# Fill matmuls at the beginnings and ends of phases, and a split made from PSUM in self attention

## The chip, the cores and the metric

The kernel runs on one core of one Trainium2 chip. The metric is the device time of the whole program in microseconds, lower is better. The engines are named as the profile names them: PE (TensorE, matmuls), PEld (its weight load), DVE (VectorE), ACT (ScalarE), POOL (GpSimd), SP (SyncE, which issues the DMAs). The clock of PE has two levels here, 1.2 and 2.4 GHz; the profile shows the granted clock of a stretch as a share of the upper one, so that 0.50 is the lower level and 1.00 the upper.

## The reference

A sequence of four layers over `x`, 32 sequences of 64 tokens, 256 wide, all in fp32. Shortened, with the heads' splitting, the scales and the masks only named:

```python
x = gated_layer(x, ctx, mask, L0)   # phases 0 and 1
x = memory_layer(x, ctx, L1)        # phase 2
x = expert_layer(x, ctx, mask, L2)  # phases 3, 4 and 5
x = gated_layer(x, ctx, mask, L3)   # phases 6 and 7

def gated_layer(x, media, mask, w):
    q, (k, v) = layernorm(x) @ Wq * scale, split(media @ Wkv)      # 16 heads of 64
    x = x + tanh(attn_gate) * (softmax(mask(q @ k.T)) @ v) @ Wo
    return x + tanh(ff_gate) * gelu(layernorm(x) @ W1) @ W2        # 1024 hidden

def expert_layer(h, enc, mask, w):
    vm = expert_mask(token_type_ids)                               # per token
    y = rms_norm(h)
    q, k, v = split(where(vm, y @ v_qkv, y @ l_qkv))               # 16 heads of 16
    q, k = rotary(q), rotary(k)
    c = softmax(causal(q @ k.T / 4)) @ v
    h = h + where(vm, c @ v_dense, c @ l_dense)                    # self attention
    h = h + (softmax(cq @ ck.T) @ cv) @ cdense                     # cross attention
    m = rms_norm(h)
    return h + where(vm, swiglu_v(m), swiglu_l(m))                 # 688 hidden
```

`memory_layer` is one attention over projected memory, a sigmoid gate, and an RMS norm.

## The kernel before

`x` stays in SBUF, 2048 tokens. The program has a setup and eight phases: gated attention, feed-forward, memory gate, self attention, cross attention, experts, gated attention, feed-forward. Between two phases, `end_phase` puts a barrier over all engines. In the profiled execution the phases open at about 20, 237, 337, 421, 633, 770, 992 and 1205 us.

Each phase works on blocks of 256 tokens (`BLK`, two tiles of 128, `BT = 2`), eight of them (`NB = 8`). For every engine `sweep` writes a `head` (the first block's start), a loop of seven `step`s and a `tail` (the last block's rest). The order on each engine is written by hand; engines wait for each other through semaphores. Class `Ring` hands the eight PSUM banks from job to job: `full_of(job)` counts fillings, `empty_of(job)` counts evacuations.

fp32 products are made as three matmuls in a reduced type, high x high, high x low and low x high (`three`, L416 to L421). So each moving or stationary operand is held as a high part and a low part.

A block's rows go this way. DVE takes statistics (`Norm.stats`, L300), POOL inverts the root, DVE normalises (L332; in self attention once for each of the two experts, L337 and L338, with `vm` and `not_vm`), and PE transposes (`Turned.transpose`, L371) into a PSUM bank. Then ACT copies the bank with the gain into `y` (`Turned.scale`, L384) and frees the bank. In most phases the high part `xh` is made by ACT from `y` (L394) and the low part `xl` by DVE (L402). In self attention DVE makes both: `Turned.split` casts `y` to `xh` (L410) and subtracts to get `xl` (L412), for each of the two jobs `xv` and `xo` (the rows of the one expert and of the other); PE's first projection `project_qk` waits for both halves (`split_done`).

Softmax runs per tile of 128 tokens: DVE takes the top and subtracts it (`less_top`, L454 and L459, counted in `less_done`), ACT takes the exponential (L464), DVE sums and inverts (L468, L470), POOL divides (L474), PE transposes the probabilities (`turn_probabilities`, L486), ACT copies them (L495), and PE multiplies with the values (`weigh`). The output's parts are `oh` and `ol`, and `project_out` follows.

In the loop of cross attention there is already a helper `keep_clock` (L1895): 8, 3 and 4 matmuls a step of the 128x128 bf16 identity against the causal table, broadcast to 512 columns, into a PSUM bank that is written afresh before it is read. Their result is not used.

Of the kernel before, what the change touches and what calls it, by code (L numbers as in the profile page):

```python
# [32 lines left out]
P = 128  # L33
# [4 lines left out]
DC = D // P  # L38
# [376 lines left out]

def three(pe, out, stationary, moving, start, stop):  # L416

    (sh, sl), (mh, ml) = stationary, moving
    pe.matmul(out, sh, mh, start=start, stop=False)  # L419
    pe.matmul(out, sh, ml, start=False, stop=False)  # L420
    return pe.matmul(out, sl, mh, start=False, stop=stop)  # L421


def pe_wait_free(pe, ring, job, t):

    if not (first(t) and ring.free(job, 0) == 0):
        pe.wait_ge(ring.empty_of(job), ring.free(job, t))

# [226 lines left out]
def gated_attention(core, n, gate):  # L655
# [35 lines left out]
    with nc.Block() as block:  # L691
# [72 lines left out]
        def _(pe):  # L764
# [255 lines left out]
def feed_forward(core, n, gate, last):  # L1020
# [20 lines left out]
    with nc.Block() as block:  # L1041
# [31 lines left out]
        def _(pe):  # L1073
# [23 lines left out]
            def head():  # L1097
                turned.transpose(pe, 0)
                up(0)
# [368 lines left out]
def self_attention(core, n):  # L1468
# [6 lines left out]
    y = place("y", [P, XC, BLK])  # L1475
# [14 lines left out]
    turned = Turned(core, n, norm, ring_x, ["xv", "xo"], y, xh, xl, f"g{n}", None)  # L1490
# [6 lines left out]
    with nc.Block() as block:  # L1497
# [26 lines left out]
        def _(pe):  # L1524
            def project_qk(t, k):
                job = f"qk{k}"
                if k == 0:
                    pe.wait_ge(turned.split_done, 2 * t + 2)
                pe_wait_free(pe, ring1, job, t)
                for c in range(XC):  # L1530
                    done = three(pe, psum[:, ring1.bank(job), :], [p[:, c, tile(k)] for p in (xh, xl)],
# [67 lines left out]
            def head():  # L1599
                turn_rows(0)  # L1600
                for k in range(BT):
                    project_qk(0, k)
                turn_qk(0, 0)
# [4 lines left out]
                score(0, 1)  # L1608
                turn_rows(1)

# [17 lines left out]
            def tail():  # L1628
                for k in range(BT):
# [16 lines left out]
        def _(act):  # L1646
# [23 lines left out]
            def head():  # L1670
                turned.scale(act, 0)
# [5 lines left out]
                turned.scale(act, 1)  # L1677
                soft.exp(act, 0, 1)

            def step(u):  # L1680
# [9 lines left out]
                turned.scale(act, u + 1)  # L1690
# [10 lines left out]
        def _(dve):  # L1701
# [27 lines left out]
            def head():  # L1729
                norm.stats(dve, 0)  # L1730
                norm.normalise(dve, 0)
                turned.split(dve, 0)
# [9 lines left out]
                turned.split(dve, 1)  # L1742
# [3 lines left out]
            def step(u):  # L1746
# [10 lines left out]
                turned.split(dve, u + 1)  # L1757
# [12 lines left out]
def cross_attention(core, n):  # L1770
# [31 lines left out]
    with nc.Block() as block:  # L1802
# [28 lines left out]
        def _(pe):  # L1831
# [60 lines left out]
            def keep_clock(bank, n):  # L1892

                for _ in range(n):
                    pe.matmul(psum[:, bank, :], core.ident_b[:, :], wide(core.causal[:, :], 1, 8), start=True, stop=True)  # L1895

# [7 lines left out]
            def head():  # L1904
                project_keys(0)
                turn_rows(0)
                project_queries(0)
                score(0, 0)
                score(0, 1)
                project_values(0, 0)  # L1910
                turn_rows(1)
                project_values(0, 1)
                project_keys(1)

            def step(u):
                pe.wait_ge(soft.less_done, BT * u - BT + 1)
                keep_clock(0, 8)
                project_queries(u)
                keep_clock(1, 3)
# [5 lines left out]
                keep_clock(ring_x.bank("xt"), 4)  # L1925
# [8 lines left out]
            def tail():  # L1934
                for k in range(BT):
# [142 lines left out]
def experts(core, n):  # L2078
# [21 lines left out]
    with nc.Block() as block:  # L2100
# [22 lines left out]
        def _(pe):  # L2123
# [23 lines left out]
            def head():  # L2147
                turned.transpose(pe, 0)
                up(0)
# [160 lines left out]
```

## Time and profile before

| | us |
|---|---|
| median of the runs | 1305.09 |
| the runs | 1304.43, 1305.09, 1309.4 |
| the profiled execution | 1309.81 |
| its span, first to last instruction | 1308.0 |
| PE busy | 1166.6 (89%) |
| PE's weight loads | 1031.1 (79%) |
| DVE busy | 781.1 (60%) |
| ACT busy | 541.1 (41%) |
| POOL busy | 435.0 (33%) |
| mean granted clock of PE | 0.948 |

The profile shows one execution. Its own time is 1309.81 us, 4.7 us above the median of the runs. Shares are averages over eight phases of different make, so a stage is read from its own stretch of the timeline. A matmul counts as busy for as long as it runs, at either level of the clock. The names in a row read output, arrow, inputs; names with `p_` are the phase's own buffers, `psum` is a bank, `cols` holds the identity and the gains.

### The profile page before, as it was taken

How to read it: one execution, taken by the hardware profiler on the slowest of the kernel's cores; microseconds unless marked ns; L12 is line 12 of the kernel's file. 1: busy time of each engine (PE TensorE's matmuls, PEld its weight loads, DVE VectorE, ACT ScalarE, POOL GpSimd, SP SyncE). 2: the span in 40 equal slices, each digit the busy share in tenths (PEclk: the TensorE clock that was granted, in tenths of full speed). 3: DMA queues.
4: the chain of work that ended last, by engine and by line, in shares of the span. 5: the costliest groups of instructions: out<-in, count | busy, mean ns of one | idle time of the engine just before them, and what ended most of it. 6: DMA issues, size and time to landing. Idle time of an engine off the chain costs nothing. (4 is left out here: it accounts for less than half of the span.)

```text
span 1308.0 us, 33700 instructions
## 1 busy us (share of the span) xinstructions
PE 1166.6 (89%) x13049; PEld 1031.1 (79%) x13049; DVE 781.1 (60%) x1524; ACT 541.1 (41%) x1067; POOL 435.0 (33%) x591
## 2 busy tenths in 40 slices
PE   4999999799896788887699859999997999997998
PEld 3899998799785566665455559999996899996998
DVE  5554554566487578878488854455443645544665
ACT  3655655222342345454366631111112666563322
POOL 4443332111254232433356623333332532431000
PEclk7999999899898799999699969999999999999899
DMA  6131121000000000000111100000000311311000
GB/s 217 43 81 40 40 74 38 9 8 5 25 31 12 2 3 3 2 3 0 34 34 34 34 14 13 12 12 24 12 12 9 82 40 40 80 40 33 17 24 25
DMA packets 47928, 41.13 MB, mean 31 GB/s; under 512 B 3400, under 2 KB 41488, under 8 KB 47760
## 3 DMA queue, kind: packets, MB, share of 16 engines
q1 hardware_dynamic: 47648, 40.52, 11.0%
q8 instruction: 27, 0.44, 0.1%
q14 instruction: 13, 0.11, 0.0%
q10 hardware_dynamic: 240, 0.06, 0.0%
HBM read 21.69 MB, written 2.10 MB: 18 GB/s over the span
## 5 line engine op out<-in xcount | busy, mean ns | idle before, releaser
L419 PE MATMUL psum<-p_xh,w_h 128*128 128x256 f32 (+2 forms) x912 | 262.9, 288 | 16.0 <-DVE p_xl L402 7.4
L420 PE MATMUL psum<-p_xl,w_h 128*128 128x256 f32 (+2 forms) x912 | 259.8, 285 | 0.0
L421 PE MATMUL psum<-p_xh,w_l 128*128 128x256 f32 (+2 forms) x912 | 259.8, 285 | 0.0
L474 POOL TENSOR_TENSOR p_e<-p_e,p_inverse 128x1024 f32<-128x1024 f32 x64 | 122.3, 1911 | 255.0 <-DVE p_inverse L470 255.0
L419 PEld LDWEIGHTS psum<-p_xh,w_h 128*128 128x128 f32 (+2 forms) x912 | 173.0, 190 | 20.4 <-DVE p_xl L412 8.1
L420 PEld LDWEIGHTS psum<-p_xl,w_h 128*128 128x128 f32 (+2 forms) x912 | 172.9, 190 | 0.6
L421 PEld LDWEIGHTS psum<-p_xh,w_l 128*128 128x128 f32 (+2 forms) x912 | 172.8, 189 | 0.0
L454 DVE TENSOR_REDUCE p_top<-psum 128x16 f32<-128x1024 f32 x64 | 78.0, 1218 | 137.0 <-PE psum L820 127.1
L419 PE MATMUL psum<-w_h,p_hid_h 128*128 128x256 f32 (+1 forms) x352 | 110.7, 315 | 0.0
L420 PE MATMUL psum<-w_l,p_hid_h 128*128 128x256 f32 (+1 forms) x352 | 108.8, 309 | 0.0
L421 PE MATMUL psum<-w_h,p_hid_l 128*128 128x256 f32 (+1 forms) x352 | 108.7, 309 | 0.0
L495 ACT ACTIVATE p_pt<-psum 128x512 f32<-128x512 f32 x128 | 70.8, 595 | 86.7 <-PE psum L486 86.7
L419 PE MATMUL psum<-w_h,p_oh 128*128 128x256 f32 (+1 forms) x304 | 96.1, 316 | 0.8 <-DVE p_ol L508 0.8
L384 ACT ACTIVATE p_y<-psum,cols 128x256 f32<-128x256 f32 x154 | 69.1, 515 | 64.1 <-PE psum L371 63.0
L420 PE MATMUL psum<-w_l,p_oh 128*128 128x256 f32 (+1 forms) x304 | 90.7, 298 | 0.0
L421 PE MATMUL psum<-w_h,p_ol 128*128 128x256 f32 (+1 forms) x304 | 90.6, 298 | 0.0
L2169 ACT ACTIVATE p_silu<-psum 114x256 f32<-114x256 f32 (+1 forms) x48 | 18.5, 386 | 173.2 <-PE psum L421 173.2
L1117 ACT ACTIVATE p_hid<-psum 128x512 f32<-128x512 f32 x64 | 38.3, 599 | 124.8 <-PE psum L421 124.8
L486 PE MATMUL psum<-cols,p_e 128*128 128x128 f32 x512 | 75.0, 290 | 15.9 <-POOL p_e L474 6.7
L486 PEld LDWEIGHTS psum<-cols,p_e 128*128 128x128 f32 x512 | 58.9, 147 | 35.2 <-issue 10.0
L459 DVE TENSOR_TENSOR p_e<-psum,p_top 128x1024 f32<-128x1024 f32 x64 | 78.4, 1225 | 8.9 <-DVE p_top L454 2.4
L468 DVE TENSOR_REDUCE p_total<-p_e 128x16 f32<-128x1024 f32 x64 | 77.5, 1211 | 5.9 <-ACT p_e L464 5.7
(198 smaller groups left out, 2832.4 us busy)
## 6 DMA issues: line engine op xcount, KB each, us to landing
p_vals<-p_staged SPq DMA_DIRECT2D x64, 256.0 KB, 3.9
w_raw<-in_w SPq DMA_DIRECT2D x24, 256.0 KB, 3.6
w_raw<-in_w SPq DMA_DIRECT2D x8, 536.0 KB, 3.6
w_raw<-in_w SPq DMA_DIRECT2D x8, 384.0 KB, 3.3
raw_w<-in_w SPq DMA_DIRECT2D x4, 512.0 KB, 7.3
out<-x SPq DMA_DIRECT2D x8, 256.0 KB, 2.1
x<-in_x SPq DMA_DIRECT2D x1, 1792.0 KB, 13.5
raw_w<-in_w SPq DMA_DIRECT2D x1, 1024.0 KB, 15.5
```

Source lines behind the costliest of these rows:

```text
L384: done = act.activation(self.y[:, j * DC + ch, :], c.psum[:, self.ring.bank(job), ch * BLK:(ch + 1) * BLK], ACT.Identity, bias=bias, scale ...
L419: pe.matmul(out, sh, mh, start=start, stop=False)
L420: pe.matmul(out, sh, ml, start=False, stop=False)
L421: return pe.matmul(out, sl, mh, start=False, stop=stop)
L454: dve.tensor_reduce(self.top[:, k, :], self.scores(k), AX.X, ALU.max).then_inc(self.top_done, 1)
L459: dve.tensor_tensor(self.e[:, k], self.scores(k), wide(self.top[:, k, :], 2, SEQ), ALU.subtract)\
L468: dve.tensor_reduce(self.total[:, k, :], self.e[:, k], AX.X, ALU.add).then_inc(self.total_done, 1)
L474: pool.tensor_tensor(self.e[:, k], self.e[:, k], wide(self.inverse[:, k, :], 2, SEQ), ALU.mult)\
L486: done = pe.transpose(core.psum[:, ring.bank(job), q * P:(q + 1) * P], soft.e[:, k, 2 * pair:2 * pair + 2, :], core.col("ident"))
L495: act.activation(pt[:, k, 4 * i:4 * i + 4, :], core.psum[:, ring.bank(job), :], ACT.Copy)\
L1117: act.activation(hid[:, 2 * i:2 * i + 2, :], psum[:, ring.bank(job), :], ACT.Gelu).then_inc(ring.empty_of(job), 1)
L2169: act.activation(silu[0:size, f % 2, :], psum[0:size, ring_g.bank(job), 0:BLK], ACT.Silu).then_inc(silu_done, 1)
```

## The change

It has two parts.

First, `keep_clock` becomes a function of the module and is called in heads and tails of all phases but the memory gate, 181 more matmuls of 128x128 against 512 bf16 columns. In heads they go to bank 7, in the tail of gated attention to bank 0, in the tails of self and cross attention to bank 3. Gated attention: 3 ahead of the transposes and 9 behind them, 5 and 5 around the first `weigh` of the tail. Feed-forward and experts: 10 ahead of the first transposes and 8 behind. Self attention: 12, 3, 6, 6 and 6 in the head, 14 in the tail. Cross attention: 8, 8, 6 and 6 in the head, 8 in the tail. In the three kinds of tails a wait for `less_done` (bank 0 to 3 read) is added ahead of the fills. The 8, 3 and 4 of the cross loop stay.

Second, self attention uses `Halved` for `Turned`. ACT writes `xh` straight from the transposed bank, with the gain, into the reduced type (`high_of_bank`, in place of `scale`). DVE makes `xl` in one instruction per half job as bank times gain minus `xh` (`low_of_bank`, in place of `split`), and now DVE frees the bank. `y` is dropped. `project_qk` waits for `xv` ahead of its first three-matmul groups and for `xo` only ahead of the third.

```diff
+class Halved(Turned):
+    def high_of_bank(self, act, t):
...
+            for ch in range(DC):
+                done = act.activation(self.xh[:, j * DC + ch, :], c.psum[:, self.ring.bank(job), ch * BLK:(ch + 1) * BLK], ACT.Copy,
+                                      scale=c.col(self.gain)[:, ch:ch + 1])
+            done.then_inc(self.high_done, 1)
+    def low_of_bank(self, dve, t):
...
+            for ch in range(DC):
+                done = dve.scalar_tensor_tensor(self.xl[:, j * DC + ch, :], c.psum[:, self.ring.bank(job), ch * BLK:(ch + 1) * BLK],
+                                                c.col(self.gain)[:, ch:ch + 1], f32(self.xh[:, j * DC + ch, :]),
+                                                ALU.mult, ALU.subtract)
+            done.then_inc(self.ring.empty_of(job), 1)
...
+def keep_clock(pe, core, bank, n):
+    for _ in range(n):
+        pe.matmul(core.psum[:, bank, :], core.ident_b[:, :], wide(core.causal[:, :], 1, 8), start=True, stop=True)
...
 # gated attention, PE
             def head():
                 project_keys(0, 0)
                 project_keys(0, 1)
+                keep_clock(pe, core, 7, 3)
                 turned.transpose(pe, 0)
+                keep_clock(pe, core, 7, 9)
                 project_queries(0, 0)
...
             def tail():
                 turn_probabilities(pe, core, soft, ring2, NB - 1, 0)
+                pe.wait_ge(soft.less_done, BT * NB)
+                keep_clock(pe, core, 0, 5)
                 weigh(NB - 1, 0)
+                keep_clock(pe, core, 0, 5)
                 turn_probabilities(pe, core, soft, ring2, NB - 1, 1)
...
 # feed-forward and experts, PE
             def head():
+                keep_clock(pe, core, 7, 10)
                 turned.transpose(pe, 0)
+                keep_clock(pe, core, 7, 8)
                 up(0)
...
 # self attention
-                if k == 0:
-                    pe.wait_ge(turned.split_done, 2 * t + 2)
                 pe_wait_free(pe, ring1, job, t)
                 for c in range(XC):
+                    if k == 0 and c % DC == 0:
+                        rows = "xv" if c == 0 else "xo"
+                        pe.wait_ge(ring_x.empty_of(rows), ring_x.drained(rows, t))
...
             def head():
+                keep_clock(pe, core, 7, 12)
                 turn_rows(0)
+                keep_clock(pe, core, 7, 3)
                 for k in range(BT):
                     project_qk(0, k)
+                keep_clock(pe, core, 7, 6)
                 turn_qk(0, 0)
...
                 score(0, 1)
+                keep_clock(pe, core, 7, 6)
                 turn_rows(1)
+                keep_clock(pe, core, 7, 6)
...
             def tail():
+                pe.wait_ge(soft.less_done, BT * NB)
+                keep_clock(pe, core, 3, 14)
                 for k in range(BT):
                     turn_probabilities(pe, core, soft, ring2, NB - 1, k)
...
-                turned.scale(act, u + 1)
+                turned.high_of_bank(act, u + 1)
...
-                turned.split(dve, u + 1)
+                turned.low_of_bank(dve, u + 1)
...
 # cross attention, PE
             def head():
                 project_keys(0)
+                keep_clock(pe, core, 7, 8)
                 turn_rows(0)
+                keep_clock(pe, core, 7, 8)
                 project_queries(0)
...
                 project_values(0, 0)
+                keep_clock(pe, core, 7, 6)
                 turn_rows(1)
                 project_values(0, 1)
+                keep_clock(pe, core, 7, 6)
                 project_keys(1)
...
             def tail():
+                pe.wait_ge(soft.less_done, BT * NB)
+                keep_clock(pe, core, 3, 8)
```

How the instructions stand on PE at the beginning of the second feed-forward, before (a row with an x and a number stands for so many in a row; L371 is the transpose, L419 to L421 are the first projection):

```order
L691 UNCONDITIONAL_BRANCH
L1072 UNCONDITIONAL_BRANCH
L371 MATMUL psum<-cols,p_xn 128x128 x4
L419 MATMUL psum<-p_xh,w_h 128x256
L420 MATMUL psum<-p_xl,w_h 128x256
L421 MATMUL psum<-p_xh,w_l 128x256
```

And now, where L459 is `keep_clock` and the other lines have shifted by 26 and more:

```order
L723 UNCONDITIONAL_BRANCH
L1109 UNCONDITIONAL_BRANCH
L459 MATMUL psum<-causal,ident_b 128x512 x10
L371 MATMUL psum<-cols,p_xn 128x128 x4
L459 MATMUL psum<-causal,ident_b 128x512 x8
L445 MATMUL psum<-p_xh,w_h 128x256
L446 MATMUL psum<-p_xl,w_h 128x256
L447 MATMUL psum<-p_xh,w_l 128x256
```

Ten fills stand between the barrier and the transposes, eight between the transposes and the projection.

On DVE, near the end of one loop step of self attention, before:

```order
L454 TENSOR_REDUCE p_top<-psum 128x16
L459 TENSOR_TENSOR p_e<-psum,p_top 128x1024
L410 CAST p_xh<-p_y 128x512
L412 TENSOR_TENSOR p_xl<-p_y,p_xh 128x512
L410 CAST p_xh<-p_y 128x512
L412 TENSOR_TENSOR p_xl<-p_y,p_xh 128x512
L468 TENSOR_REDUCE p_total<-p_e 128x16
L470 RECIPROCAL p_inverse<-p_total 128x16
```

And now, with L486, L491, L500 and L502 for what was L454, L459, L468 and L470:

```order
L486 TENSOR_REDUCE p_top<-psum 128x16
L491 TENSOR_TENSOR p_e<-psum,p_top 128x1024
L436 SCALAR_TENSOR_TENSOR p_xl<-psum,cols,p_xh 128x256 x4
L500 TENSOR_REDUCE p_total<-p_e 128x16
L502 RECIPROCAL p_inverse<-p_total 128x16
```

Two casts and two subtractions of 512 columns have become four instructions of 256 columns that read the bank; they stand at the same place, ahead of the softmax's sums. Nothing moved on POOL and SP, and on ACT the four copies into `y` have become four into `xh`.

## Rows read from the trace of the kernel before

**Rows 1.** The page, busy tenths in 40 slices: granted clock of PE
```profile
PEclk7999999899898799999699969999999999999899
```

**Rows 2.** Low-clock stretches: start:end length, busy PE PEld DVE ACT POOL, clock, DMA, GB/s
```profile
15.10:32.20 17.10, 9.58 (x42) 8.92 (x43) 11.00 (x18) 4.27 (x9) 6.98 (x11) 0.50 0.46 160
223.30:230.10 6.80, 5.87 (x73) 5.68 (x76) 1.29 (x2) 1.74 (x4) 0.00 (x0) 0.50 0.00 0
237.00:247.20 10.20, 5.13 (x23) 4.73 (x24) 5.06 (x17) 2.90 (x4) 2.60 (x6) 0.50 0.03 8
417.90:434.90 17.00, 6.35 (x18) 5.04 (x19) 6.17 (x17) 1.68 (x4) 3.45 (x9) 0.50 0.01 3
445.20:458.80 13.60, 9.80 (x55) 7.46 (x54) 10.04 (x15) 4.23 (x8) 3.33 (x2) 0.75 0.01 1
619.30:629.50 10.20, 8.73 (x87) 6.67 (x86) 1.81 (x5) 3.16 (x6) 1.90 (x1) 0.50 0.01 2
632.90:646.60 13.70, 8.32 (x34) 4.68 (x35) 5.53 (x14) 5.48 (x13) 8.04 (x13) 0.50 0.13 40
650.00:656.80 6.80, 5.82 (x18) 3.49 (x18) 5.38 (x11) 3.31 (x8) 2.62 (x2) 0.50 0.00 0
759.20:766.00 6.80, 4.49 (x45) 3.82 (x48) 2.13 (x4) 2.39 (x4) 1.90 (x1) 0.50 0.00 0
769.40:783.10 13.70, 6.49 (x29) 6.09 (x30) 6.94 (x22) 2.96 (x5) 2.66 (x9) 0.50 0.11 31
998.10:1001.60 3.50, 3.06 (x14) 3.07 (x15) 2.30 (x8) 0.73 (x3) 1.87 (x4) 0.51 0.03 7
1206.40:1216.60 10.20, 6.29 (x28) 5.89 (x29) 4.69 (x13) 2.90 (x4) 1.59 (x4) 0.50 0.00 0
sum 129.60, PE 79.93 PEld 65.54 DVE 62.35 ACT 35.75 POOL 36.95; mean PE 6.66 PEld 5.46 DVE 5.20 ACT 2.98 POOL 3.08
```

**Rows 3.** Timeline, heads: start, busy, engine, line, op [idle before, releaser]
```profile
421.48 0.75 DVE L300 BATCH_NORM_STATS2 bn<-x 128x6 f32<-128x256 f32 x2 [0.96 <-PEq L212]
...
426.22 1.97 PE L371 MATMUL psum<-cols,p_xn 128*128 128x128 f32 x8 [11.47 <-DVE p_xn L338]
...
1205.05 0.75 DVE L300 BATCH_NORM_STATS2 bn<-x 128x6 f32<-128x256 f32 x2 [0.98 <-PEq L212]
...
1208.01 1.11 PE L371 MATMUL psum<-cols,p_xn 128*128 128x128 f32 x4 [4.74 <-DVE p_xn L332]
...
1211.43 0.58 PE L419 MATMUL psum<-p_xh,w_h 128*128 128x256 f32 x1 [2.30 <-DVE p_xl L412]
```

**Rows 4.** Timeline, PE: fills in the cross loop at either clock
```profile
653.41 3.58 PE L1895 MATMUL psum<-causal,ident_b 128*128 128x512 bf16 x8
...
668.83 1.90 PE L1895 MATMUL psum<-causal,ident_b 128*128 128x512 bf16 x8
```

**Rows 5.** Windows as in rows 2: ahead of a fall, ahead of a rise
```profile
1202.90:1206.40 3.50, 0.37 (x4) 0.17 (x2) 1.81 (x6) 0.00 (x0) 0.28 (x2) 0.99 0.00 0
762.60:766.00 3.40, 3.40 (x41) 2.70 (x43) 0.00 (x0) 2.39 (x4) 0.09 (x1) 0.50 0.00 0
```

**Rows 6.** Timeline, PE: tails of self and cross attention
```profile
618.94 1.29 PE L486 MATMUL psum<-cols,p_e 128*128 128x128 f32 x6 [4.71 <-POOL p_e L474]
...
761.51 3.81 PE L486 MATMUL psum<-cols,p_e 128*128 128x128 f32 x16 [3.54 <-DVE x L2038]
```

**Rows 7.** Timeline, PE and DVE: one loop step of self attention
```profile
569.77 0.49 PE L419 MATMUL psum<-w_h,p_xh 128*128 128x512 f32 x1 [1.38 <-DVE p_xl L412]
...
573.17 1.09 PE L486 MATMUL psum<-cols,p_e 128*128 128x128 f32 x8 [0.34 <-POOL p_e L474]
...
567.43 0.42 DVE L410 CAST p_xh<-p_y 128x512 fp32r<-128x512 f32 x1
...
569.56 1.21 DVE L468 TENSOR_REDUCE p_total<-p_e 128x16 f32<-128x1024 f32 x1
...
571.14 0.88 DVE L1455 SCALAR_TENSOR_TENSOR x<-psum,not_vm,x 128x256 f32 x2
```

More of the change, by code:

```diff
@@ L413, in split @@
                .then_inc(self.split_done, 1)
+class Halved(Turned):
+    def high_of_bank(self, act, t):
+        c = self.core
+        for j, job in enumerate(self.jobs):
+            act.wait_ge(self.ring.full_of(job), self.ring.filled(job, t))
+            if not first(t):
+                act.wait_ge(self.ring.empty_of(job), self.ring.drained(job, t - 1))
+            for ch in range(DC):
[3 more added lines that the diff above has]
+    def low_of_bank(self, dve, t):
+        c, n = self.core, len(self.jobs)
+        for j, job in enumerate(self.jobs):
+            dve.wait_ge(self.high_done, n * t + j + 1)
+            for ch in range(DC):
[3 more added lines that the diff above has]
+            done.then_inc(self.ring.empty_of(job), 1)
 def three(pe, out, stationary, moving, start, stop):
@@ L1474, in self_attention @@
     xn = place("xn", [P, BT, 2, D])
-    y = place("y", [P, XC, BLK])
     xh, xl = (place(s, [P, XC, BLK], F32R) for s in ("xh", "xl"))
@@ L1489, in self_attention @@
     norm = Norm(core, n, "experts", "eps6", xn, ring_x, "xo")
-    turned = Turned(core, n, norm, ring_x, ["xv", "xo"], y, xh, xl, f"g{n}", None)
+    turned = Halved(core, n, norm, ring_x, ["xv", "xo"], None, xh, xl, f"g{n}", None)
     soft = Softmax(core, n, place, ring2, ["pt01", "pt11"])
@@ L1670, in head @@
             def head():
-                turned.scale(act, 0)
+                turned.high_of_bank(act, 0)
                 act.wait_ge(cleared, 1)
@@ L1676, in head @@
                 soft.exp(act, 0, 0)
-                turned.scale(act, 1)
+                turned.high_of_bank(act, 1)
                 soft.exp(act, 0, 1)
@@ L1731, in head @@
                 norm.normalise(dve, 0)
-                turned.split(dve, 0)
+                turned.low_of_bank(dve, 0)
                 for k in range(BT):
@@ L1741, in head @@
                 soft.less_top(dve, 0, 1)
-                turned.split(dve, 1)
+                turned.low_of_bank(dve, 1)
                 for k in range(BT):
@@ L1890, in project_out @@
                 done.then_inc(ring2.full_of("cd"), 1)
-            def keep_clock(bank, n):
-                for _ in range(n):
-                    pe.matmul(psum[:, bank, :], core.ident_b[:, :], wide(core.causal[:, :], 1, 8), start=True, stop=True)
             def turn_rows(t):
@@ L1916, in step @@
                 pe.wait_ge(soft.less_done, BT * u - BT + 1)
-                keep_clock(0, 8)
+                keep_clock(pe, core, 0, 8)
                 project_queries(u)
-                keep_clock(1, 3)
+                keep_clock(pe, core, 1, 3)
                 score(u, 0)
@@ L1924, in step @@
                 pe.wait_ge(ring_k.empty_of("k0"), ring_k.drained("k0", u))
-                keep_clock(ring_x.bank("xt"), 4)
+                keep_clock(pe, core, ring_x.bank("xt"), 4)
                 weigh(u - 1, 0)
@@ L2147, in head @@
             def head():
+                keep_clock(pe, core, 7, 10)
                 turned.transpose(pe, 0)
+                keep_clock(pe, core, 7, 8)
                 up(0)
```

## The prediction

> **What bounds the kernel now.** I read the page's clock line first. The granted clock of TensorE is under nine tenths in 8 of the 40 slices [rows 1]. I then asked for exactly the stretches in which it is low. Outside the memory gate and two cross steps they are the beginnings and ends of phases, 129.6 us of the span, all at the lower level of 1.2 GHz (a clock of 0.50; one of the stretches is half low) [rows 2]. In them PE is busy for 79.9 us. The reader should look at the PE busy column beside the length: where the two are close (223.3, 619.3, 998.1), work runs at half speed; where PE is busy half the time (237.0, 417.9, 769.4), a chain through DVE, POOL and ACT fills the rest, and clock buys nothing there.
>
> The feed-forward head shows the pattern. The phase opens at 1205.05; PE waits for normalised rows until 1208.01, transposes for 1.11 us at the low level, waits 2.30 us for ACT and DVE, and then projects without a pause at the low level until 1216.6 [rows 2, 3].
>
> In the loop of self attention the clock is full. There PE waits 1.38 us per step for `xl`, and 3 us later 0.34 us for POOL's division [rows 7]. So this step is a ring DVE, POOL, PE, not PE alone.
>
> **The fills, their price.** The change adds 181 matmuls `keep_clock` (128 x 128 stationary, 512 bf16 columns): 22 in each gated attention, 18 in each feed-forward and in the experts, 47 in self, 36 in cross attention. The same instruction already stands in the cross loop: 8 of them took 1.90 us at the full clock and 3.58 us at the low one [rows 4], 0.24 and 0.45 us each. All 181 would be 43 or 81 us of PE. PE takes its instructions in order, so a fill is free only in time in which PE would have waited; past that, all that is queued behind it moves.
>
> What hides them: ahead of the first transposes of a feed-forward block stand 10, for a wait of 1208.01 - 1205.05 = 3.0 us [rows 3]. At the full clock they take 2.4 us, at the low one 4.5 us. The clock stays up for the first 1.3 us after the phase opens (until 1206.4) [rows 2, 3], so I count 5 or 6 fast ones and the rest slow: 1.3 + 4.5 x 0.45 = 3.3 us, a push of 0.3 us, which I round away. The 8 behind the transposes lie in a wait of 2.30 us [rows 3]: 1.9 us if the clock is up by then, 3.6 us if not. The 14 ahead of self attention's end lie in a wait of 4.71 us (3.4 us of fills), the 8 ahead of cross attention's in 3.54 us (1.9 us) [rows 6]. The 12 ahead of self attention's first rows start when the phase opens, at 421.48, and have until 426.22 [rows 3]: 5.4 us at the low clock against 4.7 us. The new waits on `less_done` cost nothing: the work that they wait for lies before the division on which PE waits anyway.
>
> **Does the fill lift the clock?** Before the clock fell at 1206.4, PE had been busy for 0.37 us of 3.50 us [rows 5]. Before it rose at 766.0, PE had been busy for the whole 3.40 us [rows 2, 5]; at 1216.6 it had been at work since 1211.43 [rows 2, 3]; and at 656.8 most of the work before the rise had been fills, from 653.41 on [rows 2, 4]. With the fills PE is at work from the opening of a phase, about 6.4 us earlier than 1211.43. So I expect the rise about as much earlier, ahead of the first projection.
>
> The 3.40 us before the rise at 766.0 are transposes, which last from 761.51 to 765.32 [rows 6], and then the small matmuls of `weigh`; so here transposes helped to raise the clock. The Trainium skill says otherwise ("TensorE: Matmul & The Clock Gate", Part 4: PE-mode transpose): a transpose does not count as busy PE for the gate. By that rule the heads, where fills stand on both sides of transposes, would gain nothing; the row speaks against it here, and I keep it as a rival.
>
> **The sum, stage by stage.** Work that ran at the low level gets back 1 - 1.90 / 3.58 = 0.47 of its time [rows 4]; I write r for it. All busy times are from [rows 2], transposes from [rows 3].
>
> - Feed-forward, second: (6.29 - 1.11) r = 2.4. First: (5.13 - 1.1) r = 1.9, less 0.5 for fills that start at the low level (clock down at 237.0, at the opening): 1.4.
> - Experts: (6.49 - 1.97) r = 2.1.
> - Second gated attention, head: 3.06 r = 1.4.
> - First gated attention, end: 5.87 r = 2.7, of which I take 2.5 (ACT and DVE stand between). Head: 9.58 us are busy; keys and transposes stand ahead of most fills, so I count a little over half, 5.5 us: 2.6, less a push of 1.4 because the 3 and 9 fills come while the clock is low (12 x 0.45 = 5.4 us, three quarters of it in waits): 1.2.
> - Self attention, head: (6.35 - 1.97) r = 2.1; its transposes at full speed 0.9; a projection that may start after the first half of `xl`, 1.1 (half of the 2.13 us of the split [rows 7]); in 445.2 to 458.8 half of the time is low with PE busy, 6.8 r = 3.2, of which 2.4 because the first step then waits for POOL. Together 6.5.
> - Self attention, end: 8.73 r = 4.1 if the clock holds. PE still waits over a microsecond for the division even with 14 fills, so I take less than half, 1.8.
> - Cross attention, head: 8.32 + 5.82 us, less 3.58 us that are fills already, times r is 5.0; DVE is busy for 5.38 of the 6.80 us of the second part, so I take 3.5. End: 4.49 r = 2.1, halved for ACT's four evacuations: 1.0.
>
> That is 23.8 us.
>
> **The split of self attention** (7 steps; the head is counted above). Now ACT writes `y`, and DVE makes `xh` and `xl`, twice each: 569.56 - 567.43 = 2.13 us [rows 7]. After it ACT writes `xh` straight from PSUM, with the same four instructions, and DVE makes `xl` from PSUM in four SCALAR_TENSOR_TENSOR of 128x256. Two of that form with a PSUM operand took 0.88 us [rows 7], four 1.76 us: DVE gets back 0.37 us. I bound this by 0 (such an instruction might cost more with an f32r result) and 0.6 us. PE no longer waits for the second half of `xl`, so its 1.38 us go; but it comes to the division that much sooner, and POOL starts only after DVE's sums. So the 1.38 us come back as a wait there, and a step gains what DVE gains: 0.4 us, 7 steps 2.8 us. The ring's banks are now freed by DVE instead of ACT, over a microsecond later; the next transposes into them are a step away, and the scores in bank 0 wait behind the projection: no cost.
>
> **Total.** 23.8 + 2.8 = 26.6 us. The profiled execution took 1309.81 us (span 1308.0 and 1.8 outside it); the median of the runs is 1305.09. Its low stretches lie by chance worse than the median's. I take the middle of 1309.8 and 1305.1, 1307.4, and get 1281.
>
> **The rivals.**
>
> 1. *The clock rises, the chains hold the end.* Only places where PE works without a pause behind the fills gain: feed-forward, experts, the second attention's head and the first one's end, 1.4 + 2.4 + 2.1 + 1.4 + 2.5 = 9.8, and the steps 2.8: 12.6 us, **1295**. For it: DVE is busy for 62 of the 130 us [rows 2]. Against it: the first projections of self attention are a PE run as well.
> 2. *Transposes do not count* (the mechanism weighed above). The heads gain nothing, and the fills behind the transposes run low: 8 x 0.45 = 3.6 us in 2.3 us of wait, 1.3 us lost in each of three heads, and some 3 us in attention and cross. Left are the ends and the second attention's head (2.5 + 1.8 + 1.0 + 1.4 = 6.7) and the steps, 2.8: net about 2.6 us, **1305**. Against it: the rise after transposes at 766.0 [rows 5, 6].
> 3. *Slower: the fills do not lift the clock and push what stands behind them.* Places: 10 + 8 in the feed-forwards and the experts (4.5 in 3.0 us, 3.6 in 2.3 us, about 8 us in three heads), 6 and 6 in self attention where PE has no wait (5.4 us), attention and cross about 6 us. 19 - 2.8 = 16 us, **1323**. It decides where fewer than about four in ten of the heads rise before their projections. Against it: the rise at 656.8, at the end of eight such fills.
> 4. *The change does less than it says:* the clock still falls in the ends, where I booked half; 5 us less, 1286, inside the forecast.
>
> **How the numbers follow.** Forecast 0.65; rival 1 0.22 (a quarter of it within 0.5% of no change); rival 2 0.06; rival 3 0.03; more than forecast 0.04. The most that clock can give is 79.9 r = 37.6 us, with the steps 40 us: 1267. The range reaches from near that to rival 1: 1269 to 1296. 0.5%, 6.5 us, is about what a measurement of this kernel can tell from no change. Faster by more: 0.65 + 0.17 + 0.04 = 0.86; within: 0.05 + 0.06 = 0.11; slower 0.03.
>
> **What would show it.** In the profile after: a clock of 1.00 within 4 us of the opening of feed-forward, experts and self attention; the projections there at full speed from the first; PE's wait before the first transposes gone in favour of fills, with the transposes not over 0.5 us later than now from the phase's opening; in the self step no wait for `xl`, a wait of about 1.3 us for POOL, and a period about 0.4 us shorter. I am wrong if the rise comes after the projections have begun, or if heads have full clock and the phases are no shorter.

## The result, and the profile after

The changed kernel takes 1284.67 us (four runs, 1282.29 to 1286.81) against 1306.57 us before (four runs, 1304.43 to 1309.4). The ratio is 0.9825, with a 95% interval of 0.9803 to 0.9846. The forecast was 1281 us with a range of 1269 to 1296. The profiled execution took 1286.81 us, 23.0 us less than the one of before; by the medians the gain is 21.9 us.

The page of the changed kernel, its first lines and the granted clock of PE in 40 slices, against [rows 1]:

```profile
span 1285.0 us, 34069 instructions
...
PE 1187.6 (92%) x13230; PEld 1031.6 (80%) x13230; DVE 775.9 (60%) x1524; ACT 539.4 (42%) x1067; POOL 434.3 (34%) x591
...
PEclk8999999999899999999899999999999999999999
```

Three slices are under nine tenths, eight were. The mean clock rose from 0.948 to 0.983. PE is busy for 21 us more although the span is 23 us shorter, since the fills count as busy.

Windows of the changed kernel at the places of [rows 2] (start:end, length, busy time of PE, PEld, DVE, ACT and POOL, clock, DMA share, GB/s):

```profile
15.60:25.80 10.20, 5.62 (x21) 4.29 (x22) 5.66 (x10) 1.30 (x3) 2.36 (x7) 0.50 0.71 249
219.90:226.70 6.80, 5.99 (x141) 4.53 (x143) 1.29 (x2) 2.22 (x4) 0.00 (x0) 1.00 0.01 3
233.60:243.80 10.20, 8.99 (x59) 6.41 (x58) 6.03 (x19) 3.50 (x5) 2.60 (x6) 1.00 0.06 15
415.00:421.80 6.80, 2.81 (x7) 1.04 (x8) 2.52 (x12) 0.00 (x0) 2.68 (x9) 0.50 0.03 7
601.40:611.40 10.00, 6.69 (x96) 4.11 (x95) 5.70 (x12) 2.95 (x6) 3.80 (x2) 1.00 0.00 0
616.30:619.80 3.50, 3.16 (x11) 2.01 (x12) 2.02 (x6) 2.14 (x6) 1.75 (x5) 0.51 0.53 156
633.40:636.80 3.40, 3.40 (x13) 2.12 (x12) 1.75 (x4) 2.20 (x6) 2.19 (x1) 0.50 0.00 0
650.50:653.90 3.40, 3.40 (x11) 1.38 (x11) 3.33 (x5) 1.02 (x3) 0.38 (x2) 0.50 0.00 0
749.90:763.60 13.70, 10.12 (x68) 7.50 (x69) 7.57 (x24) 3.23 (x6) 2.85 (x10) 1.00 0.11 31
971.30:974.70 3.40, 3.40 (x14) 2.21 (x14) 1.00 (x4) 0.07 (x1) 1.64 (x4) 0.50 0.25 80
1183.50:1193.70 10.20, 8.99 (x64) 7.01 (x63) 5.98 (x16) 4.10 (x6) 1.68 (x4) 1.00 0.01 2
```

The clock is up throughout the heads of both feed-forwards (233.6, 1183.5) and of the experts (749.9), and in the ends of the first attention (219.9) and of self attention (601.4). It is still down at the start of the first attention (15.6), for 6.8 us around the opening of self attention, for three times 3.4 us in the head of cross attention (616.3, 633.4, 650.5), and for 3.4 us in that of the second gated attention.

The head of the second feed-forward, timeline of PE (start, busy, operation, idle time before it and what ended it), against the last three of [rows 3]:

```profile
1182.24 2.32 PE L459 MATMUL psum<-causal,ident_b 128*128 128x512 bf16 x10 [1.77 <-PEq L212]
1185.20 0.66 PE L371 MATMUL psum<-cols,p_xn 128*128 128x128 f32 x4 [0.64 <-DVE p_xn L332]
1185.70 1.89 PE L459 MATMUL psum<-causal,ident_b 128*128 128x512 bf16 x8
1188.16 0.39 PE L445 MATMUL psum<-p_xh,w_h 128*128 128x256 f32 x1 [0.57 <-DVE p_xl L412]
```

All 18 fills of this head run at the full clock and lie in waits. The transposes start 2.96 us after the phase's opening, as before (1208.01 - 1205.05), and the projection runs at the full clock from its first matmul.

Where the 23.0 us lie is best seen by blocks. I take each phase from the end of the phase before, and mark the first write of DVE to `x` in each of its eight blocks; "first" is the time to the first mark, "steps" from the first to the seventh, "end" from the seventh to the phase's last instruction. All in us, of the two profiled executions; "booked" is what the prediction put there.

| phase | first, before | after | steps, before | after | end, before | after | gain | booked |
|---|---|---|---|---|---|---|---|---|
| gated attention (with setup) | 71.15 | 70.42 | 148.13 | 148.05 | 16.77 | 14.22 | 3.4 | 3.7 |
| feed-forward | 20.91 | 18.86 | 68.08 | 70.52 | 11.84 | 12.18 | -0.7 | 1.4 |
| memory gate | 25.37 | 25.52 | 50.81 | 50.81 | 7.69 | 7.68 | -0.1 | 0 |
| self attention | 58.93 | 51.69 | 137.29 | 133.82 | 15.36 | 12.18 | 13.9 | 11.1 |
| cross attention | 39.34 | 37.59 | 88.99 | 88.92 | 8.74 | 7.46 | 3.1 | 4.5 |
| experts | 35.64 | 33.18 | 157.54 | 157.53 | 29.00 | 29.03 | 2.4 | 2.1 |
| gated attention | 50.25 | 49.41 | 148.25 | 148.23 | 14.20 | 14.20 | 0.9 | 1.4 |
| feed-forward | 21.43 | 18.66 | 68.07 | 70.29 | 14.18 | 14.51 | 0.2 | 2.4 |

Such a difference of two profiles holds chance too: the first block of the memory gate, which no kernel here edits, took 23.5 us with 3.4 us at the low level in one profile and 27.0 us with 10.2 us in another.

The heads of the feed-forwards gained 2.05 and 2.77 us, more than booked. Their loops then gave 2.4 and 2.2 us back, and their ends another 0.3 each. The marks show it. DVE's writes to `x` in the second feed-forward, before and then after:

```profile
1237.08 0.75 DVE L1134 SCALAR_TENSOR_TENSOR x<-psum,gates,x 128x512 f32 x1 [2.19 <-PE psum L421]
...
1248.42 0.75 DVE L1134 SCALAR_TENSOR_TENSOR x<-psum,gates,x 128x512 f32 x1 [2.18 <-PE psum L421]
```

```profile
1211.69 0.75 DVE L1173 SCALAR_TENSOR_TENSOR x<-psum,gates,x 128x512 f32 x1 [2.38 <-PE psum L447]
...
1223.44 0.75 DVE L1173 SCALAR_TENSOR_TENSOR x<-psum,gates,x 128x512 f32 x1 [2.38 <-PE psum L447]
```

A step took 11.34 us and takes 11.75 us (the first step of the second loop 11.54). No instruction was added to it, PE waits for nothing in it, and the clock is 1.00 in both. PE's matmuls simply follow each other more slowly. PE in the loop, before and then after:

```profile
1239.79 0.28 PE L419 MATMUL psum<-p_xh,w_h 128*128 128x256 f32 x1
...
1240.47 0.28 PE L419 MATMUL psum<-p_xh,w_h 128*128 128x256 f32 x1
```

```profile
1227.70 0.28 PE L445 MATMUL psum<-p_xh,w_h 128*128 128x256 f32 x1
...
1228.41 0.28 PE L445 MATMUL psum<-p_xh,w_h 128*128 128x256 f32 x1
```

From the first row of a pair to the second PE starts six matmuls: 0.68 / 6 = 0.113 us each before, 0.71 / 6 = 0.118 us each after. I call these the fast and the slow rhythm below.

In the loop step of self attention the wait for `xl` is gone (the projection at 556.84 has no idle time before it) and has come back at POOL. PE and then DVE in one step of the changed kernel, against [rows 7]:

```profile
556.84 0.50 PE L445 MATMUL psum<-w_h,p_xh 128*128 128x512 f32 x1
...
561.09 1.09 PE L518 MATMUL psum<-cols,p_e 128*128 128x128 f32 x8 [1.19 <-POOL p_e L506]
```

```profile
555.92 1.65 DVE L436 SCALAR_TENSOR_TENSOR p_xl<-psum,cols,p_xh 128x256 fp32r<-128x256 f32 x4
557.48 1.21 DVE L500 TENSOR_REDUCE p_total<-p_e 128x16 f32<-128x1024 f32 x1
```

From the start of the split to the start of the sums it is 557.48 - 555.92 = 1.56 us; it was 2.13. The step came down by just that, from 22.93 to 22.36 us.

### The profile page after: what moved, and what is told of

It is laid out like the page before. It is cut to its first block and busy times, and to the rows that moved or that the text cites. A ratio compares the mean times of both kernels' runs of the same rounds, so it can differ in the third digit from the quotient of the medians.

```text
span 1285.0 us, 34069 instructions
## 1 busy us (share of the span) xinstructions
PE 1187.6 (92%) x13230; PEld 1031.6 (80%) x13230; DVE 775.9 (60%) x1524; ACT 539.4 (42%) x1067; POOL 434.3 (34%) x591
## 5 line engine op out<-in xcount | busy, mean ns | idle before, releaser
L445 PE MATMUL psum<-p_xh,w_h 128*128 128x256 f32 (+2 forms) x912 | 258.4, 283 | 5.1 <-DVE p_xl L412 2.2
L447 PE MATMUL psum<-p_xh,w_l 128*128 128x256 f32 (+2 forms) x912 | 255.9, 281 | 0.0
L446 PE MATMUL psum<-p_xl,w_h 128*128 128x256 f32 (+2 forms) x912 | 255.7, 280 | 0.0
L445 PEld LDWEIGHTS psum<-p_xh,w_h 128*128 128x128 f32 (+2 forms) x912 | 167.8, 184 | 10.1 <-DVE p_xl L412 3.6
L446 PEld LDWEIGHTS psum<-p_xl,w_h 128*128 128x128 f32 (+2 forms) x912 | 167.8, 184 | 0.6
L447 PEld LDWEIGHTS psum<-p_xh,w_l 128*128 128x128 f32 (+2 forms) x912 | 167.9, 184 | 0.0
L486 DVE TENSOR_REDUCE p_top<-psum 128x16 f32<-128x1024 f32 x64 | 77.9, 1217 | 128.7 <-PE psum L852 123.4
L459 PE MATMUL psum<-causal,ident_b 128*128 128x512 bf16 x286 | 79.0, 419 | 12.0 <-PEq L212 12.0
L491 DVE TENSOR_TENSOR p_e<-psum,p_top 128x1024 f32<-128x1024 f32 x64 | 78.3, 1224 | 8.9 <-DVE p_top L486 2.4
L518 PE MATMUL psum<-cols,p_e 128*128 128x128 f32 x512 | 70.6, 279 | 13.8 <-POOL p_e L506 10.1
L518 PEld LDWEIGHTS psum<-cols,p_e 128*128 128x128 f32 x512 | 55.4, 141 | 33.9 <-DVE x L1499 9.7
L500 DVE TENSOR_REDUCE p_total<-p_e 128x16 f32<-128x1024 f32 x64 | 77.4, 1210 | 7.0 <-ACT p_e L496 6.7
```

What stands on the lines that cost most here:

```text
L459: pe.matmul(core.psum[:, bank, :], core.ident_b[:, :], wide(core.causal[:, :], 1, 8), start=True, stop=True)
L486: dve.tensor_reduce(self.top[:, k, :], self.scores(k), AX.X, ALU.max).then_inc(self.top_done, 1)
L491: dve.tensor_tensor(self.e[:, k], self.scores(k), wide(self.top[:, k, :], 2, SEQ), ALU.subtract)\
L500: dve.tensor_reduce(self.total[:, k, :], self.e[:, k], AX.X, ALU.add).then_inc(self.total_done, 1)
L518: done = pe.transpose(core.psum[:, ring.bank(job), q * P:(q + 1) * P], soft.e[:, k, 2 * pair:2 * pair + 2, :], core.col("ident"))
```

## The experiments

Theory, after the result: the fills hold the clock and carry most of the gain, the split the rest; the feed-forward loops' slower rhythm is a second thing, which the fills may or may not cause. Times that are set against each other here were measured together on one chip.

**The split alone.** All 181 fills and the three waits taken out; the split stays.

```diff
-                keep_clock(pe, core, 7, 10)
                 turned.transpose(pe, 0)
-                keep_clock(pe, core, 7, 8)
...
-                pe.wait_ge(soft.less_done, BT * NB)
-                keep_clock(pe, core, 3, 14)
```

> The changed kernel without its 181 fills and without the three waits ahead of the tails; the split of self attention from PSUM stays. Two readings of self attention's gain (13.9 us in the profiles). If the split gives what DVE gets back, a step of self attention comes down from 22.93 to about 22.36 us as with the whole change, the low-clock stretches at the phases' ends are all there again (some 130 us), and the time is 4 to 6 us under that of before. If the step's gain came from the clock and not from the split, a step stays at 22.9 us and the time within 1.5 us of before. A feed-forward's loop step at 11.35 us here (PE takes a 256-column matmul each 113 ns) would fit both the reading that the fills make it 11.75 us and chance; 11.75 us here would speak against the fills.

1301.18 us against 1310.68 before, ratio 0.9937 (0.991 to 0.9963): 9.5 us less where I expected 4 to 6. A step of self attention takes 22.37 us, its first block 54.32 us (58.93 before). The first blocks of cross attention, the experts, the second gated attention and the second feed-forward (21.43 us) are as before, that of the first feed-forward is 1 us longer, and both feed-forward loops run at 11.35 us. So the step's gain is the split's.

The low stretches did not all come back: they make 109 us in this profile, 137 in that of before. The first gated attention is as short as in the changed kernel, without a fill in it: a first block of 70.27 us (71.15 before, 70.42 changed) and an end of 14.2 us (16.77 and 14.22). A window over its end in this profile:

```profile
219.60:226.40 6.80, 4.22 (x119) 3.89 (x123) 1.29 (x2) 2.45 (x5) 0.00 (x0) 1.00 0.03 8
```

The low level that this end showed before (223.3) is thus not there in every execution, and that phase's 3.4 us cannot be put to the fills.

**The fills alone.** The split is made as before.

```diff
-    turned = Halved(core, n, norm, ring_x, ["xv", "xo"], None, xh, xl, f"g{n}", None)
+    turned = Turned(core, n, norm, ring_x, ["xv", "xo"], y, xh, xl, f"g{n}", None)
...
+                if k == 0:
+                    pe.wait_ge(turned.split_done, 2 * t + 2)
```

> The changed kernel with self attention's split as before (y, then xh and xl on DVE); all 181 fills stay. Theory: the fills carry most of the change, 17 to 19 of 22 us; self attention's step goes back to 22.9 us, its first block and its tail keep most of what they gained (first block about 53 us against 58.9 before and 51.7 with the whole change). Rival: self attention's head gained from the earlier start of the projection, so that its first block is back at 56 us or more and the kernel gains only some 12 us.

1294.74 us against 1310.68, ratio 0.9888 (0.9862 to 0.9914), 15.9 us less where I expected 17 to 19. A step of self attention is at 22.92 us again and its first block at 56.20 us, which is the rival's number, though not its total (some 12 us). The end of self attention takes 11.46 us to its last write to `x` and 2.90 us behind it, only 1.0 us less than before, while with the split it was 3.2 us less; with the split alone it was unchanged. Both feed-forward loops are slow, 11.75 us.

**No fills in the feed-forwards**, everything else as changed.

```diff
             def head():
-                keep_clock(pe, core, 7, 10)
                 turned.transpose(pe, 0)
-                keep_clock(pe, core, 7, 8)
                 up(0)
```

> The changed kernel without the 10 and 8 fills in the two feed-forward heads. The head's clock falls again, so the first blocks take 20.9 and 21.4 us (18.9 and 18.7 with fills). In the profile of the changed kernel a loop step of a feed-forward took 11.75 us, in that of before 11.35 us. If the fills (a loop entered at the full clock) make the loop slower, both loops go back to 11.35 us, and the time is within 1 us of the changed kernel's. If the loop's rhythm is a matter of chance or of something else, the steps can be at either and the time is about 4.8 us longer than with the same rhythm.

1289.49 us; the changed kernel beside it took 1286.6. The first blocks are at 20.62 and 21.77 us again. The first loop is fast (11.35), the second begins at 11.54 and then stays at 11.75 us. So a loop can be slow behind a head without fills; the rhythm isn't the fills' alone.

**The changed kernel again**, twice.

> The changed kernel again. If the slower loop step of the feed-forwards (11.75 us) follows from the fills, both loops show 11.75 us in this profile too. If it is chance, one of the loops, or both, show 11.35 us, and the time is 2.8 us shorter for each such loop.

1286.6 us (ratio 0.9826, 0.9801 to 0.9851), both loops slow. The second time:

> The changed kernel once more, to be compared with the kernel with transposes on the same chip. With bf16 fills ahead of the projection 5 of 6 loops of its profiles and those of the kernel without the split ran at 11.75 us from the first step, the sixth from the second on; the same is expected here, and a median of 1284 to 1287 us.

1283.73 us, the first loop fast from its first step on (11.35), the second slow. That is not what I expected, and it decides one point: the same program, with the same fills, can run the loop in either rhythm.

**One fill more at the entry of the loop.**

```diff
                 up(0)
+                keep_clock(pe, core, 7, 1)
```

> The changed kernel with one fill more per feed-forward, at the end of the head, ahead of the loop. In the profiles so far the matmuls of the head (the first projection) came each 118 ns in every kernel at the full clock, and the loop went on at 113 or at 118 ns from its first transposes on. Theory: what PE did just ahead of the loop's first transposes decides on which of the two rhythms it locks; one fill there makes at least one loop 11.35 us a step, 2.8 us less for each loop that changes. Rival: a loop entered from a head at the full clock is slow as such; both loops stay at 11.75 us and the time is 0.4 us longer.

1287.75 us, both loops slow (11.75). So this run's theory failed: one fill at the entry made neither loop fast.

**One fill ahead of the transposes in each step.**

```diff
             def step(u):
+                keep_clock(pe, core, 7, 1)
                 turned.transpose(pe, u)
```

> The changed kernel with one fill (0.22 us at the full clock) ahead of the transposes in every feed-forward loop step. Theory: the rhythm is chosen anew at each step's transposes by what stands ahead of them; with a fill there all steps take the same one, 11.57 us if the fast one (1.3 us less per loop than in the changed kernel) or 11.97 us if the slow one (1.5 us more per loop). Rival: the rhythm is carried over from step to step and a fill does nothing to it; the steps are 11.97 us.

1289.07 us. All steps take 11.98 us, the slow rhythm and the fill on top.

**Transposes in place of the fills** in the heads of the feed-forwards and the experts.

```diff
+def turn_idle(pe, core, bank, n):
+    for i in range(n):
+        pe.transpose(core.psum[:, bank, (i % 4) * P:(i % 4 + 1) * P], core.col("ident"), core.col("ident"))
...
-                keep_clock(pe, core, 7, 10)
+                turn_idle(pe, core, 7, 20)
                 turned.transpose(pe, 0)
-                keep_clock(pe, core, 7, 8)
+                turn_idle(pe, core, 7, 16)
```

> The changed kernel with PE transposes of the fp32 identity in place of the fills in the heads of the feed-forwards and the experts: 20 for 10 fills and 16 for 8 (a transpose took 0.109 us at the full clock, a fill 0.216). PE is busy for as long. Theory: transposes hold and lift the clock as fills do; the first blocks of the feed-forwards stay at 18.7 to 19.0 us and that of the experts at 33.2 us. Rival, the Trainium skill's rule (TensorE: Matmul & The Clock Gate, Part 4: PE-mode transpose) that a transpose does not count as busy for the gate: the clock falls in these heads as in the kernel before, the first blocks are at 20.9 to 21.9 us and 35.7 us, and the time is 7 us longer.

1284.64 us, ratio 0.9823. Windows over the two feed-forward heads of this kernel (columns as above), and PE in the second one:

```profile
233.20:243.40 10.20, 9.06 (x79) 8.58 (x78) 5.99 (x19) 3.96 (x6) 2.61 (x6) 1.00 0.07 18
1179.80:1190.00 10.20, 9.05 (x77) 8.58 (x76) 5.98 (x19) 3.77 (x6) 1.77 (x4) 1.00 0.01 2
```

```profile
1179.26 2.37 PE L465 MATMUL psum<-cols 128*128 128x128 f32 x20 [1.77 <-PEq L212]
1182.23 0.66 PE L371 MATMUL psum<-cols,p_xn 128*128 128x128 f32 x4 [0.59 <-DVE p_xn L332]
1182.72 1.91 PE L465 MATMUL psum<-cols 128*128 128x128 f32 x16
```

With nothing but fp32 transposes on PE from the opening to the projection, the clock is 1.00 in both heads. In the experts' head it was low at first, and rose with only transposes on PE:

```profile
748.40:751.80 3.40, 3.40 (x17) 3.40 (x17) 1.74 (x8) 0.00 (x0) 1.27 (x4) 0.50 0.44 123
751.80:758.00 6.20, 5.08 (x43) 4.61 (x42) 3.68 (x11) 2.85 (x5) 0.56 (x3) 1.00 0.00 0
```

The three first blocks take 18.46, 18.69 and 33.13 us, as with bf16 fills. So here fp32 transposes, which the profile lists as MATMUL, hold the clock and lift it as other matmuls do. The Trainium skill ("TensorE: Matmul & The Clock Gate", Part 4: PE-mode transpose) says that a matmul in transpose mode does not count as busy PE in the same way; these rows do not agree with it.

In this profile both loops were fast, and it took 1281.26 us. Was that the transposes' doing? The same kernel once more, beside the changed kernel:

> The kernel with transposes in place of the fills in the heads of the feed-forwards and the experts once more, in more rounds, beside the changed kernel on the same chip. In its first profile both feed-forward loops ran at 11.35 us a step. If transposes ahead of the projection bring PE into the faster rhythm, both loops do so again and the median is some 5 us under that of the changed kernel. If it was chance, at least one loop shows 11.75 us and the medians are within 3 us.

1283.71 us against 1283.73. The first loop was slow from its second step on, the second fast from its second step on. So transposes do not make the loop fast for certain, and the two kernels take the same time.

**No fills behind the transposes** in the heads of the feed-forwards and the experts.

```diff
                 keep_clock(pe, core, 7, 10)
                 turned.transpose(pe, 0)
-                keep_clock(pe, core, 7, 8)
                 up(0)
```

> The changed kernel without the 8 fills behind the transposes in the heads of the feed-forwards and the experts; the 10 ahead of them stay. Theory: ten fills and four transposes keep the clock up until the projections begin, and the fills behind only cover a wait of 2.3 us; first blocks within 0.5 us of the changed kernel's 18.8 us and 33.2 us, and the loop's rhythm may change since PE comes to the projections from a pause. Rival: the pause of 2.3 us makes the clock fall under the projections; first blocks 1 us or more longer.

1290.09 us; the rival was right for the feed-forwards. PE in the second feed-forward's head, and windows of the pause and of what follows it:

```profile
1182.93 2.32 PE L459 MATMUL psum<-causal,ident_b 128*128 128x512 bf16 x10 [1.77 <-PEq L212]
1185.89 0.66 PE L371 MATMUL psum<-cols,p_xn 128*128 128x128 f32 x4 [0.65 <-DVE p_xn L332]
1188.85 0.58 PE L445 MATMUL psum<-p_xh,w_h 128*128 128x256 f32 x1 [2.30 <-DVE p_xl L412]
```

```profile
1184.40:1187.80 3.40, 1.50 (x8) 0.61 (x6) 0.89 (x3) 1.19 (x3) 0.67 (x1) 1.00 0.00 0
1187.80:1194.60 6.80, 5.75 (x27) 5.75 (x28) 3.79 (x11) 1.93 (x3) 0.89 (x2) 0.50 0.01 2
```

PE pauses for 2.30 us, the clock falls at 1187.8 and stays low for 6.8 us, in which the projection starts (1188.85). The first blocks are at 20.19 and 21.45 us. In the first feed-forward PE paused for 2.30 us as well, and the clock was low for 3.4 us from 238.9 on. In the experts, with the same fills taken out, the clock was low during the ten fills (750.9 to 754.3), rose, and then held through a pause of 2.74 us; the first block took 33.19 us. So the length of the pause alone does not decide.

**One transpose more behind the transposes in each step** of the changed kernel's feed-forwards.

```diff
                 turned.transpose(pe, u)
+                pe.transpose(psum[:, 7, 0:P], core.col("ident"), core.col("ident"))
                 down(u - 1)
```

> The changed kernel with one transpose more (0.109 us, of the identity into a bank that nothing reads) behind the transposes of every feed-forward loop step. If the rhythm is chosen anew where the transposes end, all steps take the same one: 11.46 us if the faster (2 us less per loop than the changed kernel) or 11.86 us if the slower. If the rhythm is carried over from the head, the steps are at 11.86 us, 0.8 us more per loop.

1281.49 us (four runs, 1280.61 to 1281.89); the changed kernel beside it took 1283.73 (six runs, 1282.32 to 1285.98). Against the kernel before the ratio is 0.9793 (0.9758 to 0.9828). It is 2.2 us under the changed kernel, and each of its runs is under each of the changed kernel's. DVE's writes to `x` in its second feed-forward:

```profile
1207.35 0.75 DVE L1174 SCALAR_TENSOR_TENSOR x<-psum,gates,x 128x512 f32 x1 [2.31 <-PE psum L447]
...
1218.80 0.75 DVE L1174 SCALAR_TENSOR_TENSOR x<-psum,gates,x 128x512 f32 x1 [2.29 <-PE psum L447]
```

11.45 us a step, 0.11 more than the fast step of before: that is the transpose itself. All steps of both loops are at 11.45 to 11.47 us, although the heads ahead of them ran in the slow rhythm.

**A bf16 fill at the same place.**

```diff
                 turned.transpose(pe, u)
+                keep_clock(pe, core, 7, 1)
                 down(u - 1)
```

> The changed kernel with one bf16 fill (0.216 us) behind the transposes of every feed-forward loop step, at the place where one more transpose (0.109 us) had brought all 14 steps into the faster rhythm (11.46 us a step); the same fill ahead of the transposes had left them in the slower one (11.98 us). If the place decides (something between the transposes and the products that follow), the steps are at 11.57 us and the time is about 1.5 us over that of the kernel with the transpose. If the kind decides (a bf16 matmul ahead of the products), they are at 11.98 us, and the time is 5 to 6 us over it.

1285.17 us (1282.35 to 1287.88). The first loop ran at 11.54 us a step and the second at 11.97 us. Neither reading holds: both heads ran in the slow rhythm, the first loop was fast from its first step on and the second slow, and with a fill there each kept its rhythm to its end.

## Why the prediction came out near, point by point

The kernel got faster by more than 0.5%, the time lies in the range, and it is 3.7 us above the forecast. One step of the prediction failed, several terms were mis-sized, and one came out by luck; that the time is so near is in part luck too, as the misses go both ways.

- **The fills lift the clock, at no cost in waits.** Right for the feed-forwards, the experts and the ends. The second feed-forward's transposes start 2.96 us after the opening as before, and the heads of feed-forwards and experts have a clock of 1.00. Rival 3 (fills that only push) and rival 2 (transposes don't count) are excluded, the latter by the run with transposes alone. Rival 1 (the chains hold the end) booked nothing for the head and end of self attention; with the fills alone these gained 2.7 and 1.0 us, with both parts 7.2 and 3.2. In the heads of gated, self and cross attention some groups of fills run straight into the next matmul (in self attention the six at 431.92 and the six at 441.35), so they may have pushed it; the sum booked such a push in the first gated attention alone, and no run shows its size.
- **What the clock gives back where PE works without a pause.** Feed-forward heads 2.05 and 2.77 us (booked 1.4 and 2.4), experts 2.46 (2.1). These terms were right in kind and near in size.
- **The first gated attention, near by luck.** Its end gained 2.55 us (booked 2.5) and its head 0.73 (1.2). But the kernel with the split alone, without fills, has an end of 14.2 us at the full clock and a first block of 70.27 us. The profile that I read had caught a low stretch there that another execution lacks; but for the 2.4 us that the total allows for such chance (1309.8 to 1307.4), I took it for a fixed cost.
- **The step that failed:** the sum took every loop behind a head as unchanged. The two feed-forward loops and their ends took 2.8 and 2.5 us longer, 5.3 us in all, because PE went on in the slow rhythm. With 11 slow loops of 12 behind fills and 1 of 6 without, this is a likely price of the fills, though not a certain one. The profile that I read had shown both loops in the fast one. By the prediction's own sign (heads at the full clock and phases no shorter) the first feed-forward went wrong: its head is at 1.00, and the phase is 0.7 us longer. Without the slow rhythm the gain between the profiles would have been 28.3 us, against 26.6 booked; the loss hid that other terms were booked too low.
- **The split, a term mis-sized:** booked 0.4 us a step, measured 0.57. I doubled the busy time of two instructions (0.88) to 1.76 us. But neighbours overlap, and from the first start to the next operation it is 1.56 us. That a step gains what DVE gains, and that PE's wait moves to POOL (1.19 us; I said about 1.3), was right.
- **Self attention's head, right in sum and wrong in its parts:** 7.24 us measured, 6.5 and a step's 0.4 booked. I put 5.4 us of it to the clock and 1.5 to the split. The runs with one part alone show 58.93 - 56.20 = 2.7 us for the fills and 58.93 - 54.32 = 4.6 us for the split; the two add up. In the profile with the split alone the clock fell once and not twice in the first steps, so part of the 4.6 us is clock too.
- **Self attention's end, mis-sized:** 3.2 us against 1.8 booked. It needs both parts: 1.0 us with the fills alone, nothing with the split alone. In the profile with the fills alone the end itself ran partly at the low level; why the clock falls there without the split is not settled.
- **Cross attention's head, mis-sized the other way:** 1.75 us against 3.5. Its chain runs through ACT and DVE, and the low level stayed in it for 10.2 us in three pieces (616.3, 633.4, 650.5), in two of which PE was busy throughout.
- **The second gated attention's head, mis-sized:** 0.8 us against 1.4; the clock was still low in it for 3.4 us (971.3).

The parts add up in the medians too: the split alone takes 0.63% off, the fills alone 1.12%, both together 1.74%, measured together. So the fills carry about two thirds of the gain.

## What to carry to other kernels

Fills in waits that exist anyway were nearly free here (transposes 2.96 us after the opening with and without them), and they paid where PE works without a pause behind them; there the gain could be read from the busy time at the low level (2.77 us against 2.4 booked). They should reach up to the work: ten fills ahead of a pause of 2.3 us did not save the feed-forwards. A low stretch in one profile need not be there in the next, so it is worth a second profile of the kernel before it is booked as a gain. And a loop that PE bounds has to be measured step by step on both sides, since its pace at one and the same granted clock can differ by 3.6% (11.75 against 11.34 us) and hide what a change brought.

## What the runs showed of the hardware

At the full granted clock, 256-column matmuls with a new stationary each followed each other every 0.113 us in some loops and every 0.118 us in others, of the same program, with no wait between them. The head of a feed-forward showed either too. In the loops, the changes of rhythm that the traces show stand at the transposes between two blocks, and mostly the rhythm went on across them. Over all profiles in which the loop itself was unchanged, it was slow behind a head with bf16 fills in 11 loops of 12 (counted by the steps from the second on), behind a head without fills in 1 of 6, and behind transposes in 1 of 4. So the fills seem to favour the slow one. The head's clock does not explain it: with fills only ahead of the transposes the clock was low in both projections and both loops were slow, while behind transposes, with heads at the full clock, three loops of four were fast. The fills do not settle it either: of one and the same kernel one loop came out fast and others slow, and a loop behind a head without fills came out slow. One fp32 transpose more between the transposes and the products brought all 14 steps into the fast rhythm, in one profile and, by the narrow spread of the times, probably in all four runs. A bf16 fill at that place, or ahead of the transposes, did not. What in PE makes the two rhythms, and why that transpose chooses, was not found.
